# A two-layer graph transformer with routed experts: batched routing, row gathers by the experts and outputs scattered to node order

**Profiler page.** The page is one execution under the profiler, slowest core; times in us unless marked ns, Lnnn a source line. Parts: engine busy times, 40 slices in busy tenths (PEclk is TensorE's granted clock), DMA queues, the critical chain, the costliest instruction groups (busy, mean ns, idle before and its releaser), DMA issues. The chain is left out here.

```text
span 2893.0 us, 39935 instructions
## 1 busy us (share of the span) xinstructions
PE 2098.6 (73%) x10473; PEld 1585.8 (55%) x10474; DVE 1108.3 (38%) x2771; ACT 658.3 (23%) x2059; POOL 1346.4 (47%) x1299
## 2 busy tenths in 40 slices
PE   0276688200699999996449999967887499999940
PEld 0243477100466666664449999964465377777730
DVE  8611211000576766667642222226745311111112
ACT  0020133000222222223103333324432122222210
POOL 1877777777677777776460000017514500000036
PEclk9975699655799999998559999988986599999975
DMA  6122221221222222222341111125202300100113
GB/s 206 29 44 36 36 35 32 33 36 17 71 48 54 53 45 53 46 53 17 99 137 37 36 36 36 36 62 164 76 0 80 110 29 29 33 31 31 33 53 92
DMA packets 195778, 157.82 MB, mean 55 GB/s; under 512 B 103611, under 2 KB 169938, under 8 KB 195600
## 3 DMA queue, kind: packets, MB, share of 16 engines
q1 hardware_dynamic: 138430, 105.40, 12.3%
q0 software_dynamic: 54048, 51.00, 9.4%
q10 hardware_dynamic: 3250, 0.85, 0.1%
HBM read 100.60 MB, written 55.85 MB: 54 GB/s over the span
## 5 line engine op out<-in xcount | busy, mean ns | idle before, releaser
L452 POOL DMA_INDIRECT slots<-A_pay,A_ids x425 | 517.3, 1217 | 152.5 <-issue 143.8
L788 POOL DMA_INDIRECT D_hg<-table,D_pay x440 | 468.4, 1065 | 140.3 <-issue 133.6
L872 PE MATMUL bank<-D_val,D_hot 128*125 128x325 f32 x880 | 277.7, 438 | 2.3 <-DVE D_val L823 2.3
L1513 PE MATMUL bank<-W_w_in,E_xT 128*128 x896 | 268.9, 453 | 0.2 <-issue 0.2
L1605 POOL COPY C_ids<-slot 125x2 int32 (+1 forms) x25 | 6.6, 264 | 489.9 <-ACTq L108 489.7
L833 DVE TENSOR_TENSOR G_agg<-G_agg,bank 125x325 f32 x440 | 215.8, 491 | 45.1 <-DVE G_agg L833 21.8
L1403 PEld LDWEIGHTS bank<-E_xT,E_w 128*128 128x128 f32 x1792 | 210.5, 193 | 2.8
L1403 PE MATMUL bank<-E_xT,E_w 128*128 128x128 f32 x1792 | 210.7, 276 | 0.0
L1513 PEld LDWEIGHTS bank<-W_w_in,E_xT 128*128 128x128 f32 x896 | 166.5, 191 | 78.3 <-issue 2.6
L1416 PE MATMUL bank<-M_w_out,E_hT 128*128 x896 | 202.8, 379 | 0.8 <-DVE E_y L1438 0.8
L1699 POOL MEMSET K_dots<- 128x512 f32 x1 | 0.5, 525 | 422.0 <-POOLq L112 422.0
(11 more groups left out here) (329 smaller groups left out, 3584.0 us busy)
## 6 DMA issues: line engine op xcount, KB each, us to landing
E_xt<-xs SPq DMA_DIRECT2D x112, 128.0 KB, 2.0
ys<-E_y SPq DMA_DIRECT2D x112, 128.0 KB, 1.7
W_w_in<-in_L_ffn_w_T SPq DMA_DIRECT2D x32, 341.0 KB
W_w_in<-in_L_ffn_W_T SPq DMA_DIRECT2D x16, 512.0 KB
M_w_out<-in_L_ffn_W_T SPq DMA_DIRECT2D x8, 1024.0 KB
slots<-A_fill SPq DMA_DIRECT2D x8, 935.0 KB
D_pay<-slots SPq DMA_DIRECT2D x110, 68.0 KB, 1.9
xs<-A_blank SPq DMA_DIRECT2D x16, 448.0 KB, 6.5
```

The lines of the kernel that those rows point to most:

```text
L452: gp.indirect_dma_start(g["slots"], bass.IndirectOffsetOnAxis(ap=ids[:, b, u:u + 1], axis=0), pay[:, b, u, :], None).then_inc(s_scat[b], 16)
L788: gp.indirect_dma_start(hg[:, b, j, :], None, g["table"], bass.IndirectOffsetOnAxis(ap=pay[:, b, j, AT + 1:PAY].bitcast(I32), axis=0)).the ...
L872: pe.matmul(bank[4 + j][0:P, 0:VW], hot[:, b % VR, j, :], val[:, b % VR, j, :], start=True, stop=True).then_inc(s_main, 1)
L1513: mm = pe.matmul(HB[n][:, 0:half], xT[:, b, c, :], w_in["t"][:, bass.ds(e * KC + c, 1), n * half:(n + 1) * half].rearrange("p o f -> p (o ...
```

**Old kernel.**

- median of 3 runs: 2892.63 us (2892.4 to 2894.81)
- span of the profiled execution: 2893.0 us
- TensorE matmul (PE): 2098.6 us, 73%
- TensorE weight load (PEld): 1585.8 us, 55%
- VectorE (DVE): 1108.3 us, 38%
- ScalarE (ACT): 658.3 us, 23%
- GpSimd (POOL): 1346.4 us, 47%
- DMA queue of GpSimd (q0): 51.00 MB
- DMA queues of the other engines (q1): 105.40 MB

**Task.**

```python
def _L0_ffn_ref(x, Wg, bg, W1, b1, W2, b2):
    gate_scores = jnp.einsum('bsd,ed->bse', x, Wg) + bg
    topk_scores, topk_idx = jax.lax.top_k(gate_scores, K)
    topk_probs = jax.nn.softmax(topk_scores, axis=-1)
    combine = jnp.sum(topk_probs[..., None] * jax.nn.one_hot(topk_idx, E, dtype=x.dtype), axis=-2)
    out = jnp.zeros_like(x)
    for e in range(E):
        h = jax.nn.relu(jnp.einsum('bsd,hd->bsh', x, W1[e]) + b1[e])      # H = 1024
        y = jnp.einsum('bsh,dh->bsd', h, W2[e]) + b2[e]
        out = out + combine[..., e:e + 1] * y
    return out

def _L1_ffn_ref(x, router_w, w1, w2, w3):
    logits = flat @ router_w.T
    probs = jax.nn.softmax(logits, axis=-1)
    topk_probs, topk_idx = jax.lax.top_k(probs, TOP_K)
    topk_probs = topk_probs / (jnp.sum(topk_probs, axis=-1, keepdims=True) + 1e-09)
    ...
    h = jax.nn.silu(h1) * h3                                              # H = 682
    y = jnp.einsum('neh,ech->nec', h, w2)
    out = jnp.einsum('ne,nec->nc', gates, y)

x = x + _L0_gnn_ref(xn, ...) + _L0_mix_ref(xn, ...)      # xn = layernorm(x)
x = x + _L0_ffn_ref(_layernorm(x), ...)
xn = _layernorm(x)
x = x + _L1_gnn_ref(xn, ...) + _L1_mix_ref(xn, ...)
x = x + _L1_ffn_ref(_layernorm(x), ...)
```

**Modification.** Routing no longer scatters rows. It stores the normalised rows in node order (`xn`, the names of DRAM tensors are in quotes in the diff) with plain DMAs, collects all scores in one PSUM bank, and takes the top 2, the ranks and the slots of all 25 tiles in batched VectorE operations. 50 products of one-hot matrices (lane by tile of slots) then give a map from slots to nodes. The experts use this map: GpSimd gathers each tile's 128 rows from `xn` by one indirect DMA and scatters the 128 outputs to node order by another. Stages K and C load `ys` with plain DMAs. The zero stores into `xs` in the front stage go, output weights are loaded behind the row stores without pacing, and stage C works in chunks of 5 tiles and stores from ScalarE's queue. Plain transfers of 125 rows are split into rows 0 to 111 and 112 to 124 (`SPANS`).

```diff
             "table": nc.dram_tensor("table", (N, TAB), F32).ap(),
             "slots": nc.dram_tensor("slots", (SLOT * ET, PAY), F32).ap(),
-            "xs": nc.dram_tensor("xs", (XS, D), F32).ap(),
-            "ys": nc.dram_tensor("ys", (FT * SLOT, D), F32).ap(),
+            "xn": nc.dram_tensor("xn_rows", (N, D), F32).ap(),
+            "ys": nc.dram_tensor("ys", (TOPK * N + FT * SLOT, D), F32).ap(),
         }
...
                 sp.dma_start(pay[:, b, :, 0:AT], attr[:, bass.ds(n * EU, EU), :]).then_inc(s_attr[b], 16)
-                if b == 1:
-                    if at_first(r):
-                        sp.wait_ge(s_blank, 1)
-                    for c in range(2):
-                        sp.dma_start(spare[:, bass.ds(r * (2 * BLANK) + c * BLANK, BLANK)], blank[:, :]).then_inc(s_blanked, 16)
             over_rounds(sp, load, ROUNDS // 2, 2, ROUNDS % 2)
...
     for e in range(NE):
-        eng.wait_ge(pace, 3 * e + 1)
...
+                sp.wait_ge(s_xn, t + 1)
+                for first, end in SPANS:
+                    sp.dma_start(g["xn"][t * P + first:t * P + end, :], xn[first:end, t % R, :]).then_inc(s_stored[t % R], 16)
+            load_output_weights(sp, a, w_out, layer)
+            for b in range(R):
+                sp.wait_ge(s_stored[b], (T - b + R - 1) // R * 16 * len(SPANS))
...
-            def send(t, r, b):
-                gp.wait_ge(s_ids, t + 1)
-                gp.sem_inc(s_go, 1)
-                for c in range(TOPK):
-                    gp.indirect_dma_start(g["xs"], bass.IndirectOffsetOnAxis(ap=ids[:, b, c:c + 1], axis=0),
-                                          xn[:, b, :], None).then_inc(s_sent[b], 16)
...
+            for t in range(T):
+                wait_count(v, s_stored[t % R], t // R * 16 * len(SPANS))
+                wait_count(v, s_tr, t - R + 1)
+                v.tensor_scalar(xn[:, t % R, :], x[:, t, :], g["mv"][:, t, 0:1], g["rstd"][:, t:t + 1],
                                 ALU.subtract, ALU.mult).then_inc(s_xn, 1)
...
+            for k, of in enumerate((score, less)):
+                v.tensor_reduce(top[:, :, k], of[:, :, :], AXX, ALU.max).then_inc(s_top, 1)
+                v.wait_ge(s_top, n + 1)
+                v.tensor_tensor(tie[:, :, :], of[:, :, :], over_experts(top[:, :, k]), ALU.is_equal).then_inc(s_top, 1)
+                v.wait_ge(s_top, n + 2)
+                v.tensor_tensor(tie[:, :, :], tie[:, :, :], ranks, ALU.mult).then_inc(s_top, 1)
+                v.wait_ge(s_top, n + 3)
+                v.tensor_reduce(tie_max[:, :], tie[:, :, :], AXX, ALU.max).then_inc(s_top, 1)
+                v.wait_ge(s_top, n + 4)
+                v.tensor_tensor(hot[:, k, :, :], tie[:, :, :], over_experts(tie_max[:, :]), ALU.is_equal).then_inc(s_top, 1)
...
+            v.tensor_tensor(both[:, :, :].rearrange("p e t -> p t e"), hot[:, 0, :, :], hot[:, 1, :, :], ALU.add).then_inc(s_rank, 1)
...
+            v.tensor_tensor_scan(cum[:, :, :].rearrange("p e t -> p (e t)"), g["ones"][0:P, 0:1].broadcast_to([P, NE * T]),
+                                 both[:, :, :].rearrange("p e t -> p (e t)"), 0.0, ALU.mult, ALU.add).then_inc(s_rank, 1)
...
+            for k in range(TOPK):
+                v.tensor_tensor(own[:, k, :, :], hot[:, k, :, :], cum[:, :, :].rearrange("p e t -> p t e"), ALU.mult).then_inc(s_slot, 1)
+            v.wait_ge(s_slot, 2)
+            v.tensor_reduce(slotf[:, :], own[:, :, :, :].rearrange("p k t e -> p (k t) e"), AXX, ALU.add).then_inc(s_slot, 1)
...
+            for c in range(PAIRS // CH):
+                pairs = slice(c * CH, (c + 1) * CH)
+                wait_count(v, s_got, c - 1)
+                v.tensor_tensor(at_lane[:, c % 2, :, :], lane[:, pairs].unsqueeze(2).broadcast_to([P, CH, SLOT]),
+                                g["lane_no"][0:P, :].unsqueeze(1).broadcast_to([P, CH, SLOT]), ALU.is_equal)
+                v.tensor_tensor(at_tile[:, c % 2, :, :], tile[:, pairs].unsqueeze(2).broadcast_to([P, CH, FT]),
+                                g["lane_no"][0:P, 0:FT].unsqueeze(1).broadcast_to([P, CH, FT]), ALU.is_equal).then_inc(s_at, 1)
+                v.wait_ge(s_at, 2 * c + 1)
+                v.tensor_tensor(at_tile[:, c % 2, :, :], at_tile[:, c % 2, :, :],
+                                value[:, pairs].unsqueeze(2).broadcast_to([P, CH, FT]), ALU.mult).then_inc(s_at, 1)
...
+            kept = bank[1][:, 0:FT]
+            v.wait_ge(s_got, PAIRS // CH)
+            v.scalar_tensor_tensor(out=empty[:, :], in0=kept, scalar=0.0, in1=spare[:, :],
+                                   op0=ALU.is_equal, op1=ALU.mult).then_inc(s_maps, 1)
+            v.tensor_scalar(second[:, :], kept, float(N) + 0.5, float(N), ALU.is_ge, ALU.mult).then_inc(s_maps, 1)
+            v.wait_ge(s_maps, 2)
+            v.scalar_tensor_tensor(out=place[:, :], in0=kept, scalar=-1.0, in1=empty[:, :],
+                                   op0=ALU.add, op1=ALU.add).then_inc(s_maps, 1)
+            v.scalar_tensor_tensor(out=row[:, :], in0=kept, scalar=-1.0, in1=second[:, :],
+                                   op0=ALU.add, op1=ALU.subtract).then_inc(s_maps, 1)
+            v.wait_ge(s_maps, 4)
+            v.tensor_scalar(token[:, :], row[:, :], 0.0, None, ALU.max).then_inc(s_maps, 1)
             if layer == 1:
...
+            turn(0)
+            for t in range(T):
+                if t + 1 < T:
+                    turn(t + 1)
+                mm = score_tile(t)
+            pe.wait_ge(s_counted, 1)
+            pe.matmul(bank[0][0:P, 0:NE], g["before"][0:P, 0:P], part[:, :], start=True, stop=True)
+            pe.matmul(bank[0][0:P, NE:2 * NE], g["ones"][0:P, 0:P], part[:, :], start=True, stop=True).then_inc(s_summed, 1)
+            for c in range(PAIRS // CH):
+                pe.wait_ge(s_at, 2 * c + 2)
+                for m in range(CH):
+                    mm = pe.matmul(bank[1][:, 0:FT], at_lane[:, c % 2, m, :], at_tile[:, c % 2, m, :],
+                                   start=c + m == 0, stop=c * CH + m == PAIRS - 1)
+                mm.then_inc(s_got, 1)
...
+def move_tiles(gp, g, token, place, xt, y, s_x, s_tr, s_ys, s_st):
+    def load(t):
+        wait_count(gp, s_tr, t - 1)
+        gp.indirect_dma_start(xt[:, t % 2, :], None, g["xn"],
+                              bass.IndirectOffsetOnAxis(ap=token[:, t:t + 1], axis=0)).then_inc(s_x[t % 2], 16)
     for t in range(3):
-        load(t, t % 2)
-    over_tiles(sp, tile, FT, 4)
-    sp.wait_ge(s_st[0], FT // 2 * 16)
-    sp.wait_ge(s_st[1], FT // 2 * 16)
-def relu_experts(nc, g, w_in, w_out, tile_map, tile_row):
+        load(t)
+    for t in range(FT):
+        if t + 3 < FT:
+            load(t + 3)
+        gp.wait_ge(s_ys, t + 1)
+        gp.indirect_dma_start(g["ys"], bass.IndirectOffsetOnAxis(ap=place[:, t:t + 1], axis=0),
+                              y[:, t % 2, :], None).then_inc(s_st[t % 2], 16)
+    gp.wait_ge(s_st[0], FT // 2 * 16)
+    gp.wait_ge(s_st[1], FT // 2 * 16)
...
+def load_pair(eng, g, yg, t, sem):
+    rows = g["ys"][0:TOPK * N, :].rearrange("(k t p) f -> t p k f", k=TOPK, p=P)
+    for first, end in SPANS:
+        eng.dma_start(yg[first:end, :, :], rows[t][first:end, :, :]).then_inc(sem, 16)
...
+        @block.sync
+        def _(sp):
+            for c in range(T // CH):
+                wait_count(sp, s_x, (c - 1) * CH)
+                for k, rows in enumerate(pair_rows(g, c * CH, CH)):
+                    for first, end in SPANS:
+                        sp.dma_start(yg[first:end, c % 2, k, :, :], rows[first:end, :, :]).then_inc(s_y[c % 2], 16)
...
+        @block.scalar
+        def _(act):
+            for c in range(T // CH):
+                tiles = slice(c * CH, (c + 1) * CH)
+                act.wait_ge(s_x, (c + 1) * CH)
+                for first, end in SPANS:
+                    act.dma_start(rows[first:end, tiles, :], x[first:end, tiles, :]).then_inc(s_out, 16)
+            act.wait_ge(s_out, T // CH * len(SPANS) * 16)
...
-                sp.wait_ge(s_x, n + 2)
-                load_input_weights(sp, a, w_in, 1, n)
+            for t in range(R):
+                load_pair(sp, g, yg[:, t, :, :], t, s_y[t])
+            for t in range(T):
+                sp.wait_ge(s_x, t + 1)
+                if t + R < T:
+                    load_pair(sp, g, yg[:, t % R, :, :], t + R, s_y[t % R])
+                if t < NE * KC:
+                    load_input_weights(sp, a, w_in, 1, t)
             load_update_weights(sp, a, w_up)
...
-            def fetch(t, b):
-                gp.tensor_copy(pr[:, b, :], tile_of(g["prob"], t))
-                gp.tensor_copy(ids[:, b, :], tile_of(g["slot"], t)).then_inc(s_ids, 1)
-                gp.wait_ge(s_ids, t + 1)
-                gp.sem_inc(s_go, 1)
-                for c in range(TOPK):
-                    gp.indirect_dma_start(yg[:, b, c, :], None, g["ys"],
-                                          bass.IndirectOffsetOnAxis(ap=ids[:, b, c:c + 1], axis=0)).then_inc(s_y[b], 16)
+            def weigh(t, b):
```

(150 more changed lines are left out.)

204 lines of the change are left out of this document (74 added, 130 removed).

**Predicted.** The prediction took work paced by GpSimd and by small steps as what the change shortens. Its terms, 15 + 25 + 20 + 55 + 2 - 10 = 107 us off 2893, gave 2786 us, between 2745 and 2822.

**Outcome.** Run time went down by 4.7%.

The changed kernel takes 2755.31 us (median of 4 runs, 2752.82 to 2757.35), where the kernel before took 2892.52 us (median of the 4 runs compared with it). The ratio is 0.9534, 95% interval 0.9519 to 0.9548: 137 us faster. The profiled execution has a span of 2755.6 us.

A forecast was written before the change was run, and what follows sets the result against it.

The forecast's parts named there:

- The first step that failed: Layer 0's routing: 9.2 MB of output weights at 159 GB/s land at about 103 us and set the end; 15 us off.
- The row loop: Routing: two transposes and two score products per tile on TensorE, 0.49 us a product, about 45 us in all.
- The one-hot products: Routing: 50 products of one-hot matrices after the batched selection, 25 us.
- The batched chain: Routing: about 35 short VectorE operations over all tiles, 12 us.
- The maps: Routing: maps and probabilities at its end, some 8 us.
- Layer 1's routing: Same loop as layer 0 but only 5.6 MB of weights to load; 25 us off.
- Keys and values: Layer 1 key/value stage: 50 gathers leave GpSimd, TensorE becomes the bound, 25 tiles lose about 20 us.
- The combine: Last stage, 111 us: plain loads of 6.4 MB take 40 us, last additions and store 12 more; 55 us off.
- The second step that failed: Experts: indirect transfers hide except first load and last store, landing 4.0 us after issue; about 10 us given back, both layers.
- The rival of the prediction: Experts: late gathers cost 112 tiles 1.2 us each, combine gains 28 us less; 2948 us; chance of slower 0.03.
- The front: Front stage: dropping the unused zero stores gives 2 us.

**Why the prediction was right on the time and wrong on two of its steps.**

The prediction gave 2786 us and a range of 2745 to 2822; the kernel took 2755.31 us, 137 us less than before where 107 were forecast. Routing gave 38 us more than forecast and the experts' indirect transfers cost 18 us more, so the time lies in the range partly by luck: with the forecast cost of those transfers it would be about 2737 us (an estimate, 2755 less 18), below the range.

**The main cause.** In the kernel before, GpSimd issued 200 indirect row transfers on the path that sets the end of four stages: 100 scatters in the two routings, 100 gathers in the key/value stage and the combine. Each took 1.19 to 1.23 us to issue and 0.3 us or more to the next. With only the routings' scatters replaced by plain stores of the same rows in node order, the kernel before took 2837.24 us (ratio 0.9804). With only the gathers of the two later stages replaced by plain loads of as many bytes, it took 2818.56 us (ratio 0.9745). Added as differences from their common baseline of 2890.32 us, the two are 53 and 72 us, 125 of the 137. By the stages of their profiled executions they are 56 and 78 us; the front, whose code is the same, was 11 and 12 us longer in these two executions (why isn't known). The change still needs 224 such transfers, but puts them beside TensorE's work in the experts: in two stretches of 411 and 478 us they cost about 1 us each. The 137 are what is left after the cost of these transfers at the ends of the stages, told below.

**Batching pays only after that.** With the scatters put back into the changed kernel's routing it took 2832.22 us, 77 us more, and its routings took 111.2 and 113.1 us, against 116.1 and 108.5 before the change and 72.9 and 74.0 with it. With the per-tile steps kept and the scatters gone they took 87.2 and 81.2. So of layer 0's 43.2 us, 28.9 come from the stores alone, 4.9 from batching alone, and the rest only from both. From first to last transpose the kernel before needs 3.5 us a tile in layer 0, 2.8 with batching alone, 2.6 with the stores alone and 1.15 with both. So the chain of small steps and the scatters don't run freely side by side: in the trace before, GpSimd idles 21.1 us until VectorE has a tile's slots, and VectorE 29.2 us until scatters have landed and free a row buffer:

```profile
DVE R_xn L1162 <- DMA xs<-R_xn,R_ids: 29.2, 8, 5.3
POOL xs L1139 <- DVE R_ids L1201: 21.1, 18, 3.7
```

**The first step that failed: routing of layer 0.** The prediction let the output weights (9.2 MB by its figure, 9.5 in the trace), queued behind the row stores, land at 103 us of this stage, at 159 GB/s, and took 15 us off. The stage took 72.9 us and gave 43.2. 159 GB/s was the mean of what the loop before asked for, at a DMA share of 0.54 and with loads that waited for the tiles' slot numbers; it was no limit. Three microseconds of that same loop already show 336 GB/s (first line), and as soon as the weights had the queue to themselves the trace after shows 352 GB/s at a share of 1.09 (second line), until the stream is over (last line):

```profile
1413.00:1416.00 3.00, 3.00 (x15) 2.93 (x15) 2.10 (x21) 0.37 (x1) 2.39 (x3) 0.50 1.00 336
1437.00:1452.00 15.00, 1.35 (x6) 1.26 (x6) 12.90 (x37) 0.13 (x1) 0.00 (x0) 0.50 1.09 352
1452.00:1460.00 8.00, 8.00 (x39) 8.00 (x39) 5.28 (x6) 0.00 (x0) 0.00 (x0) 0.50 1.10 349
1462.00:1474.00 12.00, 11.24 (x53) 11.06 (x52) 6.12 (x12) 0.00 (x0) 0.00 (x0) 0.50 0.00 0
```

By 1462 us the stream was over, 55 us after the first transpose, and TensorE's first product with these weights started at 1492.3 us without a wait. The Trainium skill, "DMA: Bandwidth & Descriptors", Specifications, states about 358 GB/s as the HBM limit of a core, half of what a stack gives its two cores. The 352 GB/s of this trace lie within 2% of it, but this kernel runs on one core, and no run here shows that this limit set the rate.

**The terms of routing.** The row loop was put at 45 us, with 0.49 us for each of its 100 products (which makes 49), and took 30: two transposes and two score products a tile, 16.3 and 21.4 us busy in all, which overlap. The one-hot products were put at 25 us and took 21.6. The batched chain was put at 12 us and took 15 (1437 to 1452 us, with the first one-hot matrices). The maps and the wait for the first gather behind the one-hot products took 6, where 8 were put for maps and probabilities. Layer 1's routing, in which the weights weren't forecast to set the end, was put at 25 us off and gave 34.5; there it is the row loop, 27.6 us from first to last transpose as in layer 0, that was put too high. The two routings are 38 us more than forecast, more than the whole miss of 30.

**Keys and values.** Forecast 20 us off, as the bound passes from GpSimd to TensorE. The stage lost 19.8 us; POOL fell from 98.98 us busy in 153 to 41.10 in 133, while TensorE, with about the same work (119.99 and 115.74 us), is now busy for 95.19 of the middle 100 us (1930 to 2030), against 93.87 of 110 before (1960 to 2070). This step was right.

**The combine.** Forecast 55 us off; it lost 54.7, but by luck. The forecast's own terms, 40 us of loads and 12 behind them, are 52 of the 111 and would be 59 off. From the first load on the combine took 42.5 us, less than these 52, since loads and stores together moved 251 GB/s in its middle 30 us, not 159. Against that stands a gap of 13.6 us ahead of the first load, where the kernel before issued its first gather after 4.7. Tile-by-tile plain loads in the kernel before made a combine of 53.4 us, so the gain is that of the loads; the chunks and the second queue together are worth some 7 us, 42.5 against the 50.0 us from first load to end without them.

**The second step that failed: what was given back.** About 10 us were forecast for first loads and last stores, as landing times of 4.0 us. With plain moves in the experts (other rows, as many bytes) the kernel took 2727.19 us, so the indirect ones cost 28 us. Of these 3.4 are starts, 2 lie within the steps, and 23 lie between the last output and the next stage, which waits 14.5 and 13.6 us where it waited 3.9 and 3.5. With plain stores of the outputs and GpSimd's gathers kept, the kernel took 2729.51 us and the wait in layer 1 was 3.4 us; with the transfers in a loop instead of written-out code it took 2755.39 us and the wait was 14.4 us. So the scatters bring the wait, and the form of the code doesn't. It isn't the landing: after the last scatter the data had moved within 3 us, and nothing ran for 10 more:

```profile
2701.00:2702.00 1.00, 0.00 (x0) 0.00 (x0) 0.00 (x0) 0.00 (x0) 0.10 (x1) 1.00 0.35 123
2703.00:2704.00 1.00, 0.00 (x0) 0.00 (x0) 0.00 (x0) 0.00 (x0) 0.00 (x0) 0.50 0.00 0
2712.00:2713.00 1.00, 0.00 (x0) 0.00 (x0) 0.00 (x0) 0.00 (x0) 0.00 (x0) 0.50 0.00 0
```

In these 10 us GpSimd was in a DRAIN, the instruction that ends its part of the stage, 9.2 us long (9.3 in layer 0), and the barrier to the next stage stood behind it. With the outputs stored plainly the DRAIN took 6.1 us, but came with the last gather, 37 us ahead of the last output, and cost nothing. What makes it so long stays open. The number of transfers doesn't explain it, as the front stage of the kernel before ends on its 425th scatter with a DRAIN of 2.1 us, and GpSimd starts the next stage 4.8 us after that scatter:

```profile
729.65 1.19 POOL L452 DMA_INDIRECT slots<-A_pay,A_ids  x1 [0.30 <-issue]
735.60 0.25 POOL L780 IOTA D_row_no<- 128x125 f32 x1 [4.76 <-POOLq L112]
```

**The rival of the prediction,** in which each of 112 expert tiles waits for its late gather and the kernel takes 2948 us, did not come: the experts took 411.4 and 478.5 us against 410.2 and 478.4.

**The front.** The zero stores that went away were worth nothing that shows: routing of layer 0 started at 1407.4 us against 1404.4, and 2 us were forecast. Five executions with the changed kernel's front start it between 1402.9 and 1407.4 us, so 2 us would not be seen.

**What to carry to other kernels.**

Count the indirect transfers that GpSimd issues in a stage, at 1.5 us each, and compare the sum with what the other engines need there: 112 of them cost about 1 us beside an expert stage at full TensorE, while 50 scatters, 75 us by this count, cost a routing with per-tile steps 27 to 29 us, and 50 gathers a combine 57. Look also at what GpSimd does last in a stage: here a scatter there cost some 10 us more. A rate in GB/s read from a busy stretch may be only what that stretch asked for, as the 159 GB/s were here; read it beside the DMA share before using it as a limit. When two chains pace a loop at nearly the same rate, test them in both combinations, as the pair can give more than the two alone: 78 us in the two routings, where the stores alone gave 56 and batching alone nothing.

**What the runs showed of the hardware that was not expected.**

A stage whose last work is an indirect scatter of 128 rows by GpSimd, behind experts' steps, held up the next stage for 13.6 to 15.0 us after the last output, and a plain store in the same place for 3.4 to 4.0. Most of the difference is GpSimd's DRAIN, the instruction that ends its stage, 9.2 to 9.3 us long behind 112 gathers and scatters, looped or written out, and 2.1 us behind 425 scatters of the front stage. Plain transfers in rows of 1 KB ran at 251 GB/s with loads and stores mixed (DMA share 0.86), and the weights' stream at 348 to 352 GB/s.
